# Two graph-attention layers: the adjacency loaded as bytes and turned in byte pairs, with the final masks written by ScalarE

**Profile.** The page is one execution under the profiler, slowest core; times in us unless marked ns, Lnnn a source line. Parts: engine busy times, 40 slices in busy tenths (PEclk is TensorE's granted clock), DMA queues, the critical chain, the costliest instruction groups (busy, mean ns, idle before and its releaser), DMA issues. The chain is left out here.

```text
span 1073.5 us, 27634 instructions
## 1 busy us (share of the span) xinstructions
PE 901.4 (84%) x11508; PEld 744.5 (69%) x11508; DVE 897.8 (84%) x1648; ACT 608.6 (57%) x672; POOL 51.3 (5%) x59
## 2 busy tenths in 40 slices
PE   7644999987999889998888950388999999999990
PEld 6534999987999889998787950354555555555550
DVE  6956888989998999988999976989888788778825
ACT  3685899967899677996755711344414225134101
POOL 1030000000000000000000000800000000000000
PEclk9756999989999999999999985689999999999996
DMA  8865355615555245530210003301130321303000
GB/s 179 221 118 190 82 116 108 108 35 184 104 109 104 59 159 118 99 82 22 126 54 22 2 1 101 79 1 50 49 89 12 99 60 39 89 16 92 0 10 11
DMA packets 50686, 85.88 MB, mean 80 GB/s; under 512 B 1346, under 2 KB 42756, under 8 KB 45828
## 3 DMA queue, kind: packets, MB, share of 16 engines
q0 software_dynamic: 4608, 33.56, 17.1%
q1 hardware_dynamic: 41732, 48.47, 14.3%
q10 hardware_dynamic: 4224, 2.10, 0.7%
HBM read 96.54 MB, written 21.14 MB: 110 GB/s over the span
## 5 line engine op out<-in xcount | busy, mean ns | idle before, releaser
L825 PE MATMUL bank<-moving,ring 128*128 128x99 bf16 (+1 forms) x6656 | 455.7, 219 | 18.9 <-DVE ring L786 18.9
L825 PEld LDWEIGHTS bank<-moving,ring 128*128 128x128 fp8e4 x6656 | 390.9, 98 | 24.3 <-issue 11.5
L741 ACT ACTIVATE ring<-s_rows,scores 128x1024 fp8e4<-128x1024 f32 x320 | 340.5, 1141 | 107.9 <-PE bank L825 97.6
L1283 PE MATMUL bank<-moving,pair 128*128 128x387 bf16 x1792 | 299.9, 329 | 3.8 <-DVE evac L1372 3.8
L1283 PEld LDWEIGHTS bank<-moving,pair 128*128 128x128 fp8e4 x1792 | 175.6, 98 | 128.1 <-DVE evac L1372 4.2
L825 PE MATMUL bank<-moving,masks 128*128 128x99 bf16 x1536 | 211.8, 211 | 33.3 <-DVE evac L795 18.0
L825 PEld LDWEIGHTS bank<-moving,masks 128*128 128x128 fp8e4 x1536 | 152.5, 100 | 33.4 <-issue 24.7
L756 DVE TENSOR_SCALAR ring<-s_rows,neg_d 128x1024 uint8<-128x1024 f32 x192 | 131.5, 748 | 10.4 <-PE bank L825 6.6
L1210 ACT ACTIVATE small<-small 128x4 f32<-128x4 f32 x24 | 4.9, 205 | 219.1 <-DVE small L1156 180.3
L421 ACT ACTIVATE raw_masks<-bank 128x1024 fp8e4<-128x1024 bf16 x128 | 121.9, 1028 | 6.8 <-PE bank L413 5.2
L777 DVE SCALAR_TENSOR_TENSOR ring<-ring,masks 128x1024 int32<-128x1024 int32 x80 | 97.6, 1220 | 20.9 <-ACT ring L741 20.9
(11 more groups left out here) (218 smaller groups left out, 602.7 us busy)
## 6 DMA issues: line engine op xcount, KB each, us to landing
adj_tiles<-in_adj_dram POOLq DMA_DIRECT2D x32, 1024.0 KB, 8.4
masks_kept<-masks SPq DMA_DIRECT2D x4, 4096.0 KB, 13.0
pair<-masks_kept SPq DMA_DIRECT2D x8, 2048.0 KB, 9.8
s_rows<-score_rows SPq DMA_DIRECT2D x16, 512.0 KB, 3.6
feat<-in_x_dram SPq DMA_DIRECT2D x4, 512.0 KB, 6.1
values_kept<-masks SPq DMA_DIRECT2D x1, 2048.0 KB, 12.2
s_rows<-score_rows SPq DMA_DIRECT2D x8, 256.0 KB, 9.6
out_dram<-result ACTq DMA_DIRECT2D x8, 256.0 KB, 2.3
```

What stands on the lines that cost most here:

```text
L741: last = act.activation(below[:, k * C:(k + 1) * C], s_rows[:, h % 2, :], ACT.Sign, bias=scores[:, j, h:h + 1], saturate=False)
L825: last = pe.matmul(bank[b][:, at + lo:at + hi], mask, moving[:, j, h, lo:hi], start=first, stop=(j == T - 1), skip_group_check=True)
L1283: last = pe.matmul(bank[2 * t + side][:, 0:PARTS * K1], pair[:, y, side, j * R + t * P:j * R + (t + 1) * P], moving1[:, j, side * PARTS * ...
```

**Starting point.**

- Measured time, median of 3: 1074.69 us
- Span of the profiled execution: 1073.5 us
- TensorE busy, share of the span: 901.4 us, 84%
- TensorE weight loads: 744.5 us, 69%
- VectorE: 897.8 us, 84%
- ScalarE: 608.6 us, 57%
- GpSimd: 51.3 us, 5%
- DMA moved: 85.88 MB

**Computes.**

```python
# layer 0 (x: 4096 x 128, adj: 4096 x 4096 int32)
Wh = (h @ W).reshape(N, H, D)
s_src = einsum('nhd,hd->nh', Wh, a_src); s_dst = einsum('nhd,hd->nh', Wh, a_dst)
e = s_src[:, None, :] + s_dst[None, :, :]
e = where(e >= 0, e, 0.2 * e)
e = where(adj[:, :, None] > 0, e, NEG_INF)
h_prime = einsum('ijh,jhd->ihd', softmax(e, axis=1), Wh)
x = layernorm(x + elu(h_prime.reshape(N, H * D)))
# layer 1, the same adjacency
x_tan = logmap0(x)
e = leaky_relu(x_tan @ a[:D] + (x_tan @ a[D:]).T, 0.2)
scores = where(adj > 0, e, NEG_INF)
x = layernorm(x + proj(expmap0(softmax(scores, axis=1) @ x_tan)))
```

**Patch.** The adjacency is loaded as uint8 instead of bfloat16, into four row-tile buffers (AHEAD) instead of two. Two bytes are read as one bfloat16 element by the turn, so a chunk has 16 groups instead of 32. The rows of x, the adjacency and the output are assigned to tiles so that a pair of tiles holds even and odd rows. ScalarE's eviction of a group (1024 elements of 16 bits) computes 64 * v + 0x8080, which is the finished pair of mask bytes, and writes it into the buffer of the chunk's parity; the raw buffer and VectorE's cleaning are gone. In all mask buffers the bytes of two source tiles now alternate, so the Sign and compare outputs are written, and the stationary operands read, at a step of two bytes, in both layers. Of the 32 units of a chunk 22 instead of 20 have their "below" from ScalarE, and 14 instead of 12 are direct. The loops over chunks are written out.

```diff
+    def adj_rows(q, r):
+
+        some = bass.ds(q * 2 * P, 2 * P) if not isinstance(q, int) else slice(q * 2 * P, (q + 1) * 2 * P)
+        return adj[some, :].rearrange("(p r) n -> r p n", r=2)[r]
...
-    ON_ACT = [who == "A" for who in H * "AVAVAAVA"]
+    ON_ACT = [who == "A" for who in H // 2 * ("AVAVAAVA" "AVAAVAAA")]
...
-    DIRECT = [how == "D" for how in H * "DD-D----"]
+    DIRECT = [how == "D" for how in H // 2 * ("DD-D----" "DD-D-D--")]
     GQ = 8
-    QT = T // GQ
+    QT = PAIRS // GQ
     Q = CT * QT
+    AHEAD = 4
...
-        masks = sb("masks", [P, T * C], FP8, fast0)
-        raw_masks = sb("raw_masks", [P, T * C], FP8, fast0)
+        masks = sb("masks", [P, 2, T * C], FP8, fast0)
         ring = sb("ring", [P, SLOTS, 2, JU * C], FP8, fast0)
-        adj_tiles = sb("adj_tiles", [P, 2, N], BF16, fast0)
+        adj_tiles = sb("adj_tiles", [P, AHEAD, N], U8, fast0)
...
         def load_adj(pool, b, t):
 
-            pool.dma_start(adj_tiles[:, t % 2, :], adj[bass.ds(b * C + t * P, P), :]).then_inc(adj_in[t % 2], 16)
+            pool.dma_start(adj_tiles[:, t % AHEAD, :], adj_rows(b * (CT // 2) + t // 2, t % 2))\
+                .then_inc(adj_in[t % AHEAD], 16)
 
         def turn_group(pe, b, q):
 
             t = q // QT
             if q % QT == 0:
-                pe.wait_ge(adj_in[t % 2], b * (8 * CT) + 16 * (t // 2 + 1))
-            if isinstance(b, int) and b == 0 and q < 4:
-                pass
-            else:
-                hold(pe, turned_out, b * Q + (q - 3))
+                pe.wait_ge(adj_in[t % AHEAD], 16 * (b * (CT // AHEAD) + t // AHEAD + 1))
+            if b > 0 or q >= 4:
+                pe.wait_ge(turned_out, b * Q + (q - 3))
             dst = turn_bank[q % 4][:, :].bitcast(BF16)
+            src = adj_tiles[:, t % AHEAD, :].bitcast(BF16)
             for k in range(GQ):
                 j = (q % QT) * GQ + k
-                last = pe.transpose(dst[:, k * P:(k + 1) * P], adj_tiles[:, t % 2, j * P:(j + 1) * P], ident_b[:, :])
+                last = pe.transpose(dst[:, k * P:(k + 1) * P], src[:, j * P:(j + 1) * P], ident_b[:, :])
             last.then_inc(turned, 1)
 
         def take_group(act, b, q):
 
             t, j = q // QT, (q % QT) * GQ
-            hold(act, turned, b * Q + (q + 1))
-            dst = raw_masks[:, :].rearrange("p (j i) -> p j i", i=C)
+            act.wait_ge(turned, b * Q + (q + 1))
+            dst = masks[:, b % 2, :].bitcast(U16).rearrange("p (j i) -> p j i", i=C)
             act.activation(dst[:, j:j + GQ, t * P:(t + 1) * P],
-                           turn_bank[q % 4][:, :].bitcast(BF16).rearrange("p (j i) -> p j i", i=P),
-                           ACT.Relu, scale=2.0, saturate=False).then_inc(turned_out, 1)
+                           turn_bank[q % 4][:, :].bitcast(U16).rearrange("p (j i) -> p j i", i=P),
+                           ACT.Copy, bias=BOTH_SIGNS, scale=float(TWO)).then_inc(turned_out, 1)
...
-        def clean_masks(dve, b, g):
-
-            if g == 0:
-                dve.wait_ge(turned_out, b * Q + Q)
-            here = slice(g * (JU * C // 4), (g + 1) * (JU * C // 4))
-            dve.tensor_scalar(masks[:, :].bitcast(I32)[:, here], raw_masks[:, :].bitcast(I32)[:, here], TWOS, SIGNS,
-                              ALU.bitwise_and, ALU.bitwise_or).then_inc(mask_ready, 1)
...
-                load_adj(pool, 0, 1)
-                for t in range(2, CT):
-                    pool.wait_ge(turned, (t - 1) * QT)
+                for t in range(1, AHEAD):
+                    load_adj(pool, 0, t)
+                for t in range(AHEAD, CT):
+                    pool.wait_ge(turned, (t - AHEAD + 1) * QT)
                     load_adj(pool, 0, t)
...
-                for g in range(UH):
-                    clean_masks(dve, 0, g)
...
+        def j_tile(half, k):
+
+            return half.rearrange("p (q i r) -> p q i r", i=C, r=2)[:, k // 2, :, k % 2]
...
-                last = act.activation(below[:, k * C:(k + 1) * C], s_rows[:, h % 2, :], ACT.Sign,
+                last = act.activation(j_tile(below, k), s_rows[:, h % 2, :], ACT.Sign,
                                       bias=scores[:, j, h:h + 1], saturate=False)
...
-                last = dve.tensor_scalar(below[:, k * C:(k + 1) * C], s_rows[:, h % 2, :], neg_d[:, h, j:j + 1],
+                last = dve.tensor_scalar(j_tile(below, k), s_rows[:, h % 2, :], neg_d[:, h, j:j + 1],
                                          float(TWO), ALU.is_lt, ALU.mult)
             last.then_inc(compared, 1)
...
-            if clean and g + 1 < UH:
-                clean_masks(dve, c, g + 1)
...
-            m = masks[:, :].bitcast(I32)[:, g * (JU * C // 4):(g + 1) * (JU * C // 4)]
+            m = masks[:, c % 2, :].bitcast(I32)[:, g * (JU * C // 4):(g + 1) * (JU * C // 4)]
             done = unit_ready if DIRECT[u] else below_ready
-            if clean:
-                dve.wait_ge(mask_ready, c * UH + (g + 1))
+            if u == 0:
+                dve.wait_ge(turned_out, (c + 1) * Q)
...
-                        mine = slice(k * C + t * P, k * C + (t + 1) * P)
+                        mine = slice(t * P, (t + 1) * P)
+                        of_below = j_tile(below, k)[:, mine]
                         if DIRECT[u]:
-                            of_all = masks[:, j * C + t * P:j * C + (t + 1) * P]
-                            weighed = ((of_all, 0, PARTS * K0), (below[:, mine], 0, W0))
+                            of_all = j_tile(masks[:, c % 2, :], j)[:, mine]
+                            weighed = ((of_all, 0, PARTS * K0), (of_below, 0, W0))
                         else:
-                            weighed = ((above[:, mine], 0, PARTS * K0), (below[:, mine], PARTS * K0, W0))
+                            weighed = ((j_tile(above, k)[:, mine], 0, PARTS * K0), (of_below, PARTS * K0, W0))
...
-                                        hold(act, mask_ready, c * UH + UH)
+                                    if q == 0 and c > 0:
+                                        act.wait_ge(unit_done, SLOTS + c * U)
+                                        act.wait_ge(kept, c * 16)
                                     take_group(act, c + 1, q)
...
-                    dve.wait_ge(mask_ready, UH)
                     units(0, range(DVE_ROT))
-                    with dve.Fori(0, NC - 1) as c:
+                    for c in range(NC - 1):
                         units(c, range(DVE_ROT, U))
-                        hold(dve, kept, c * 16 + 16)
-                        dve.wait_ge(unit_ready, c * U + U)
-                        clean_masks(dve, c + 1, 0)
                         for u in range(DVE_ROT):
-                            units(c + 1, (u,), u < UH)
+                            units(c + 1, (u,))
...
+        def j_tile1(half, j):
+
+            return half.rearrange("p (q i r) -> p q i r", i=R, r=2)[:, j // 2, :, j % 2]
...
-                                last = dve.tensor_scalar(below[:, j * R:(j + 1) * R].bitcast(U8), s, neg_d1[:, 0, j:j + 1],
+                                last = dve.tensor_scalar(j_tile1(below.bitcast(U8), j), s, neg_d1[:, 0, j:j + 1],
```

More of the change, by code:

```diff
@@ L29 @@
 TWO = 0x40
-TWOS = 0x40404040
-SIGNS = 0x80808080 - (1 << 32)
+BOTH_SIGNS = float(0x8080)
 WIDEST = 150.0
@@ L56, in two_layer_gat, with paired @@
     T = N // P
-    x_rows = x.rearrange("(t p) f -> p t f", p=P)
-    out_rows = out.rearrange("(t p) f -> p t f", p=P)
+    PAIRS = N // (2 * P)
+    x_rows = x.rearrange("(q p r) f -> p q (r f)", p=P, r=2)
+    out_rows = out.rearrange("(q p r) f -> p q (r f)", p=P, r=2)
+    def paired(ap):
+        return ap.rearrange("p (q r) f -> p q (r f)", r=2)
+    def adj_rows(q, r):
+        some = bass.ds(q * 2 * P, 2 * P) if not isinstance(q, int) else slice(q * 2 * P, (q + 1) * 2 * P)
+        return adj[some, :].rearrange("(p r) n -> r p n", r=2)[r]
     CT = 8
@@ L244, in general_attention, with by_parity, in_tiles @@
                 B = N // BANK
+                def by_parity(ap):
+                    return ap[:, :].rearrange("p (q k r) -> p q r k", k=P, r=2)
+                def in_tiles(ap):
+                    return ap[:, :].rearrange("p (q r k) -> p q r k", k=P, r=2)
                 with nc.Block() as block:
@@ L252, in _ @@
                                 sp.dma_start(v[:, :, :], values_kept).then_inc(loaded, 16)
-                            with sp.Fori(0, T) as it:
-                                sp.wait_ge(adj_used, it + 1)
-                                sp.dma_start(adj_tile[:, :], adj[bass.ds(it * P, P), :]).then_inc(adj_in, 16)
+                            with sp.Fori(0, PAIRS) as iq:
+                                for r in range(2):
+                                    sp.wait_ge(adj_used, iq * 2 + (r + 1))
+                                    sp.dma_start(adj_tile[:, :], adj_rows(iq, r)).then_inc(adj_in, 16)
                     @block.vector
@@ L261, in _ @@
                             dve.wait_ge(loaded, 16 if values_in is not None else 32)
```

(80 more changed lines are left out.)

10 lines of the change are left out of this document (6 added, 4 removed).

**Outcome.** The edit saved 3.3% of the run time.

The kernel takes 1039.38 us (median of 4 runs, 1036.29 to 1040.3) beside 1074.57 before (median of 4, 1074.14 to 1074.98). The ratio is 0.9669, 95% interval [0.9654, 0.9683]: 3.3% faster.

A forecast was written before the change was run, and what follows sets the result against it. The prediction took TensorE and VectorE to share layer 0's middle-stage limit, with VectorE idle at the prologue's end. Prologue 17 plus middle stage 32 gave 49 us, minus some for collisions: 1028 us, range 1000 to 1062.

The forecast's parts named there:

- What was removed from each engine: Middle stage, per chunk: VectorE loses 13 us of 121, TensorE a net 4 to 6 us, ScalarE 16 evictions (15.3 us).
- The period: Middle stage: the time per chunk should fall from 130 to about 123 us.
- the middle stage as a whole: Layer 0's four chunks: three times 7 us plus 11 for the last, 32 us gained.
- TensorE becomes the limit: Middle stage: TensorE limits a chunk at about 116 us, with fewer gaps waiting for masks.
- The unit split: Middle stage, per chunk: VectorE loses eight compares (5.5 us) and two XORs (about 2.4); TensorE's wider matmuls add 3 us.
- The last chunk: Layer 0's last chunk, without turns and VectorE's alone, gains most, about 11 us.
- The prologue: Before the first unit: cleaning (4.9 us) and most of the 15.6 us wait go; 17 us counted.
- GpSimd's weighing: Prologue: it comes sooner because its loads are issued earlier; no separate size given within the 17 us.
- The rival: Layer 0: the two-byte step slows compares (19 us a chunk) or weight loads; kernel near 1100 us; chance of slower 0.13.
- Layer 1: Layer 1 is bound by 387-column matmuls and should keep its time.

**Why the prediction was right, and where it missed.**

The forecast was 1028 us in a range of 1000 to 1062, faster with a chance of 0.84. The kernel went from 1074.6 to 1039.4 us. In this part the prologue is what runs before the first unit, the middle stage is layer 0's four chunks from there to the close of the last, and the unit split is how a chunk's 32 units are shared out: 22 instead of 20 have their Sign from ScalarE, and 14 instead of 12 are direct.

**Main cause of the outcome.** Of the 36.4 us by which the profiled span fell, 28.0 lie in layer 0's middle stage, and what made most of them is the work that the byte path takes from all three engines: half of TensorE's turns, all of VectorE's cleaning, half of ScalarE's evictions. When as many turns, cleanings and evictions as before were put back into the changed kernel, with two row-tile buffers instead of four and the old unit split, the middle stage took 538.4 us; with that split and none of the rest, 511.3 us. That is 27.1 us. The rest of the sum, from 544.3 to 516.3 us: the loops over chunks written out in the kernel before took 7.2 us off alone (537.1); the byte-pair layout and the mask buffer per chunk parity leave a difference of 1.3 (538.4 beside 537.1), no more than scatter; the new unit split costs 5.0 (516.3 beside 511.3). Added alone to the changed kernel, with the new split, as many turns as before cost 9.4 us and eight cleaning operations a chunk 10.1. The other 7.6 of the 27.1 us fall to the evictions, the row-tile buffers and the interplay of the parts, which these runs do not divide; the evictions and the buffers were not tried alone.

**What was removed from each engine was sized well in sum.** The forecast said 13 us of VectorE and 4 to 6 us of TensorE per chunk; the second chunk shows 12.7 (128.7 to 116.0 us) and 5.6 (126.2 to 120.7 us). For the parts of TensorE's sum the agreement is looser: 128 turns were priced at 7 to 9.7 us a chunk, and added to the changed kernel they raised its busy time by 5.4.

**The period was read from a wrong stretch.** The forecast said that a chunk would go from 130 to about 123 us. The 130 us were the length of a stretch that had been cut at round times. From one chunk's close to the next it was 138.1 us before and 129.8 after. The difference forecast, 7 us a chunk, was near the 8.2 and 7.7 us measured in the second and third chunk. That the middle stage as a whole came near the forecast, 28.0 us beside 32, is in part luck: 7.2 us of it came from the written-out loops, which the forecast gave no price, and without them it would be 20.8.

**"TensorE becomes the limit" was half right.** After the change TensorE is busy 120.7 of 129.8 us and VectorE 116.0. But eight operations given back to VectorE, 4.3 us of its time, lengthened that chunk by 2.8 us, and turns that added 5.4 us to TensorE lengthened it by 2.8 us as well. Each unit passes from ScalarE or VectorE through VectorE to TensorE, and work added to VectorE or to TensorE turned into time in part. In the first of these two runs the granted clock was also lower (0.97 beside 0.99), so a share of its 2.8 us may be the clock's.

**The unit split has the wrong sign.** The forecast counted eight fewer compares and two fewer XORs as relief. With the old split put back alone, the kernel took 1034.05 us instead of 1039.38 (ratio to before 0.9621, interval [0.9602, 0.964], beside 0.9669 [0.9654, 0.9683]). In the second chunk the new split takes 7.4 us from VectorE, adds 3.6 us of wider matmuls to TensorE, and VectorE waits 11.9 us for ScalarE's Signs instead of 2.4. Only in the last chunk, which has no turns, is it 2.5 us ahead. The old split was not tried together with the altered prologue told of below.

**The last chunk gained less.** Forecast 11 us, measured 6.2 (128.6 to 122.4). VectorE's busy time there fell by 10.6 us (121.7 to 111.1); the forecast took all of it as time, and VectorE idles 11.3 us of the chunk now.

**The prologue gave 8.1 us and not 17.** This is the largest error. The idle 15.6 us for the last turned group and the 4.9 us of cleaning did go, 20.5 us together. But VectorE's seven value sides (value columns weighted for scores above or below zero) now end at 81.4 us instead of 69.0, for two reasons that the forecast did not have. First, eight groups are turned among the projections (the matmuls of x with W) as before, but eight groups are four row tiles now instead of two; TensorE waits for the transfers of tiles (2.37, 2.85 and 1.22 us for three of them) and has a lower granted clock after them (0.76 of full speed in the mean from 24 to 31 us, where it had 1.00), and the sides start at 46.0 us instead of 40.7. Second, GpSimd's weighing, which the forecast took as a gain because it comes sooner, now runs beside VectorE's sides: they take 35.4 us instead of 28.3. Before, GpSimd's weighing began at 72.4 us, when VectorE's sides were done. With only four groups among the projections and GpSimd held back until VectorE was through, the sides started at 38.6 us and took 28.3 us, and the kernel took 1030.7 us, although GpSimd's work then ended the prologue (its last operation ended at 76.0 us, the first compare began at 78.3). The two were altered together; they are told apart by the start and the length of the sides. The Trainium skill, GPSIMD Engine Reference, section Key points, says that GpSimd shares its SBUF interfaces with VectorE, with contention where VectorE's instruction runs in a two-port mode or has two SBUF inputs; the traces agree for an operation with two inputs, at 1694 ns in the mean beside 1220. A copy with one input was slowed too, 625 ns in the mean beside 188; in which mode it ran, no run here shows.

**The rival did not happen.** The strongest way to a slower kernel was that the step of two bytes slows VectorE's compares or TensorE's weight loads. Compares took 750 ns (748 before), Signs 1140 ns (1141 to 1142 before), weight loads 98 ns (98 before). The Trainium skill, SBUF — State Buffer, section Door 1: The DMA port swizzle, says that consecutive accesses to one 16-byte line run at full bandwidth, and gives 16 one-byte elements as how far a stride is free; the traces agree with it for a step of two.

**Layer 1 kept its time**, as forecast: 437.2 us beside 437.5 from the close of layer 0's last chunk to the end.

**A term was missing.** The forecast gave the loops no price. Written out in the kernel before they were worth 7.2 us in the middle stage, 3.0 of them in the first chunk and 0.4 in the last. The waits of TensorE's turns for its own matmuls went from 3.7 us in 9 places to 0.2 in one with it; what in a loop costs the 7.2 us was not tried.

**What to carry to other kernels.**

Take the period of a repeated stage from one event to its next occurrence, never from a stretch cut at round times, and when two engines are both busy nine tenths of it, count relief of either as time only in part. When units of a pipeline get bigger (a group here holds two tiles' worth of bytes), look at every place that counts in groups: the eight groups kept among the projections asked for twice as many row tiles so early. And work that moves earlier on GpSimd is not free if it lands beside VectorE's: the same kernel was 8.7 us faster (1030.7 beside 1039.4) with GpSimd made to wait and fewer turns placed early.

**What the runs showed of the hardware that was not expected.**

- GpSimd and VectorE slow each other: VectorE's copy of 32 elements took 625 ns in the mean beside GpSimd's work, 188 ns without it, but three of the four took 183 to 230 ns and one 1908, from 47.16 us until GpSimd's operation beside it ended (49.02 us); GpSimd's cast of 1056 elements 2093 beside 1069 ns, its two-input operation 2991 beside 2111 ns.
- One-byte outputs at a step of two, and one-byte stationary operands at a step of two, ran at the price of contiguous ones (750 beside 748 ns, 98 beside 98 ns).
- Loading the adjacency as bytes instead of bfloat16 halves the bytes written (33.56 to 16.78 MB) but not the transfers' time: the queue's packets took 17.1% of 16 DMA engines' span before and 16.8% after, which is 5.7 and 5.4 us of all engines for each of the 32 row tiles. The int32 side (128 rows of 4096 numbers, 2.1 MB read for each tile) is unchanged.
- Loops over three chunks cost 7.2 us of 544, in a stage where TensorE and VectorE were each busy over nine tenths of the time.
